# Attention and binary convolution: the xt loads regrouped in the head, and the residue of xt computed on GpSimd throughout

### Which function is being tuned?

```python
def _L0_conv_ref(x, w1, b1):            # x: (4, 256, 64, 64) f32, w1: (16, 256)
    xf = x.reshape(B, C, N)             # N = 4096
    f = jnp.einsum('kc,bcn->bkn', w1, xf) + b1[None, :, None]
    energy = jnp.einsum('bkn,bkm->bnm', f, f)
    attention = jax.nn.softmax(energy, axis=-1)
    out = jnp.einsum('bcm,bnm->bcn', xf, attention)
    return x + out.reshape(B, C, H, W) * 0.1

def _block(x, weights, gamma, beta):    # weights: (256, 256, 3, 3)
    a = _binary_act(x)                  # forward: sign(x)
    bw = _binarize_weights(weights)     # forward: mean(|w|) * sign(w)
    y = jax.lax.conv_general_dilated(a, bw, (1, 1), ((1, 1), (1, 1)), ...)
    yhat = (y - mean(y)) * rsqrt(var(y) + 1e-5)   # over batch and pixels
    return yhat * gamma[None, :, None, None] + beta[None, :, None, None] + x

x = _L0_conv_ref(x, L0_conv_w1, L0_conv_b1)
x = _block(x, L1_conv_weights, gamma, beta)
```

### Which lines change?

The residue of xt for the second to fourth images moves from VectorE to GpSimd, which now does it at the end of a step, after its cast of P. ScalarE still rounds these halves. In the head, no xt chunk is issued until all pieces of x and the rows f_rows(0, 0) and f_rows(0, 1) are; three chunks follow together, and the other five are issued in block t = -1, at g = 2, 4, 6, 8 and 10, where the kernel before issued two.

```diff
--- before.py
+++ after.py
@@ -341,29 +341,25 @@
             sp.dma_start(col[:], cols).then_inc(col_in, 16)
             for s in range(2, XP):
                 load_piece(s)
-            load_xt(0)
-            load_xt(1)
             f_rows(0, 0)
             for s in range(XP, SL):
                 load_piece(s)
             f_rows(0, 1)
-            load_xt(2)
-            load_xt(3)
-            f_rows(1, 0)
-            load_xt(4)
-            f_rows(1, 1)
+            for m in range(XB):
+                load_xt(m)
+            for h in range(2):
+                f_rows(1, h)
             scan_rows(1)
             for s in range(FU):
                 e_rows(s)
-            load_xt(5)
             load_res(0)
             for t in range(-1, NT):
                 b, q = divmod(t, CH)
                 for g in range(G):
                     if g == 1 and 0 <= t + 1 < NT:
                         energy_rows(t + 1)
-                    if t == -1 and g in (2, 3):
-                        load_xt(XG - 4 + g)
+                    if t == -1 and g in (2, 4, 6, 8, 10):
+                        load_xt(XB + g // 2 - 1)
                     if g == 7 and t >= 0:
                         load_r(t)
                     if g == 1 and t >= 2:
@@ -659,14 +655,6 @@
                 nc.vector.tensor_tensor(Pl[:, e % RP, :], P[:, e % 2, :], Ph[:, e % RP, :].bitcast(F32),
                                         ALU.subtract).then_inc(pl_done, 1)
 
-            def lower_x(h):
-                m, p = divmod(h, 2)
-                k = h % (2 * XG)
-                tiles = slice(2 * k, 2 * k + 2)
-                dve.wait_ge(xh_done, h + 1)
-                nc.vector.tensor_tensor(xl[:, tiles, :], landed[m % XB][:, 2 * p:2 * p + 2, :],
-                                        xh[:, tiles, :].bitcast(F32), ALU.subtract).then_inc(xl_done, 1)
-
             def scale_top(t, c):
                 dve.wait_ge(r_in, 16 * (t + 1))
                 if c == 0:
@@ -774,9 +762,6 @@
                     row_weights(t + 1)
                 if g == 10 and 0 <= t + 1 < NT:
                     row_sum(t + 1)
-                h = split_at(*divmod(n - 1, G))
-                if h is not None:
-                    lower_x(h)
                 if projected(t, g) is not None:
                     split_f(projected(t, g), None)
                 if t == NT - 2 and 9 <= g < 9 + 3 * CT:
@@ -798,8 +783,9 @@
                 m, p = divmod(h, 2)
                 k = h % (2 * XG)
                 tiles = slice(2 * k, 2 * k + 2)
-                pool.wait_ge(xt_in[m % XB], 16 * (m // XB + 1))
-                nc.gpsimd.tensor_copy(xh[:, tiles, :], landed[m % XB][:, 2 * p:2 * p + 2, :]).then_inc(xh_done, 1)
+                if m < XG:
+                    pool.wait_ge(xt_in[m % XB], 16 * (m // XB + 1))
+                    nc.gpsimd.tensor_copy(xh[:, tiles, :], landed[m % XB][:, 2 * p:2 * p + 2, :]).then_inc(xh_done, 1)
                 pool.wait_ge(xh_done, h + 1)
                 nc.gpsimd.tensor_tensor(xl[:, tiles, :], landed[m % XB][:, 2 * p:2 * p + 2, :],
                                         xh[:, tiles, :].bitcast(F32), ALU.subtract).then_inc(xl_done, 1)
@@ -842,6 +828,9 @@
                     join(t - 1, part // 4)
                 if part in (3, 5):
                     add_x(t - 1, part // 5)
+                h = split_at(*divmod(n - 1, G))
+                if h is not None:
+                    lower_x(h)
                 if t == NT - 2 and g == 4:
                     pool.wait_ge(f_filled, FJ * NB * FU)
                     for k in range(2):
```

### What did one profiled run look like?

The page is one execution under the profiler, slowest core; times in us unless marked ns, Lnnn a source line. Parts: engine busy times, 40 slices in busy tenths (PEclk is TensorE's granted clock), DMA queues, the critical chain, the costliest instruction groups (busy, mean ns, idle before and its releaser), DMA issues. The chain is left out here.

```text
span 1950.1 us, 39991 instructions
## 1 busy us (share of the span) xinstructions
PE 1886.0 (97%) x15232; PEld 1640.9 (84%) x15232; DVE 1581.6 (81%) x2187; ACT 1418.1 (73%) x2787; POOL 1157.9 (59%) x802
## 2 busy tenths in 40 slices
PE   6899999999999999999999999999999999999992
PEld 2798999998998999998999999999998999874440
DVE  7777777789987877889977877789878788858788
ACT  5777777778877777778777777788777777653335
POOL 5456655665655556665665656665655555559941
PEclk7899999999999999999999999999999999999996
DMA  7111211111112111122112110122110012235019
GB/s 224 32 43 58 64 32 43 32 65 64 66 43 64 58 41 41 32 73 92 56 52 70 32 38 22 42 75 65 32 32 31 32 33 79 102 115 227 1 43 388
DMA packets 57518, 133.37 MB, mean 68 GB/s; under 512 B 9840, under 2 KB 9840, under 8 KB 56432
## 3 DMA queue, kind: packets, MB, share of 16 engines
q1 hardware_dynamic: 57232, 130.71, 20.0%
q10 hardware_dynamic: 96, 0.10, 0.0%
HBM read 84.45 MB, written 33.62 MB: 61 GB/s over the span
## 5 line engine op out<-in xcount | busy, mean ns | idle before, releaser
L811 POOL CAST Ph<-P 128x1024 fp32r<-128x1024 f32 x496 | 736.0, 1484 | 667.3 <-ACT P L547 667.3
L649 DVE TENSOR_REDUCE nb<-scw 128x1 f32<-128x512 f32 (+1 forms) x988 | 681.4, 690 | 275.0 <-PE scw L436 269.2
L558 ACT ACTIVATE scw<-scw,nb 128x512 f32<-128x512 f32 (+1 forms) x988 | 655.8, 664 | 311.9 <-DVE nb L649 311.6
L454 PE MATMUL accb<-Ph,xh 64*128 64x512 f32 x2048 | 806.7, 394 | 1.3 <-ACT tb L568 1.3
L454 PE MATMUL acct<-Ph,xh 64*128 64x512 f32 x2048 | 803.0, 392 | 0.0
L454 PE MATMUL accb<-Ph,xl 64*128 64x512 f32 x2048 | 800.4, 391 | 0.0
L454 PE MATMUL acct<-Ph,xl 64*128 64x512 f32 x2048 | 796.5, 389 | 0.0
L659 DVE TENSOR_TENSOR Pl<-P,Ph 128x1024 fp32r<-128x1024 f32 x512 | 642.0, 1254 | 20.7 <-ACT Ph L552 15.9
L454 PE MATMUL acct<-Pl,xh 64*128 64x512 f32 x2048 | 635.7, 390 | 0.0
L454 PE MATMUL accb<-Pl,xh 64*128 64x512 f32 x2048 | 632.0, 388 | 0.0
L547 ACT ACTIVATE P<-ee 128x1024 f32<-128x1024 f32 x512 | 526.5, 1028 | 68.5 <-PE ee L427 51.3
(11 more groups left out here) (174 smaller groups left out, 1356.4 us busy)
## 6 DMA issues: line engine op xcount, KB each, us to landing
wk<-xt SPq DMA_DIRECT2D x32, 512.0 KB, 4.1
xres<-x SPq DMA_DIRECT2D x32, 512.0 KB, 3.8
x<-xres SPq DMA_DIRECT2D x32, 512.0 KB, 2.8
xr<-x SPq DMA_DIRECT2D x24, 512.0 KB, 8.7
out<-xr SPq DMA_DIRECT2D x24, 512.0 KB, 4.6
R<-rd SPq DMA_DIRECT2D x32, 256.0 KB, 3.1
xn<-x SPq DMA_DIRECT2D x16, 512.0 KB, 12.8
An<-x SPq DMA_DIRECT2D x12, 512.0 KB, 4.8
```

Of the source, the lines that this page charges most:

```text
L454: return pe.matmul(to[:, :], w[rows, g * GM + k, c * 128:(c + 1) * 128], p[rows, s, k * QC:(k + 1) * QC], start=g == 0 and i == 0, stop=g ...
L558: nc.scalar.activation(to, to, ACT.Exp, bias=nb[:, t % 2, w:w + 1], accum_out=bsum[:, t % 2, w:w + 1]).then_inc(bsum_done, 1)
L649: nc.vector.tensor_reduce(nb[:, t % 2, w:w + 1], of, AX.X, ALU.max, negate=True).then_inc(nmax_done, 1)
L811: nc.gpsimd.tensor_copy(Ph[:, e % RP, :], P[:, e % 2, :]).then_inc(ph_done, 1)
```

### How long did it take before?

| | us |
|---|---|
| Time, median of 3 runs | 1952.06 (1951.98 to 1954.84) |
| The profiled execution, its own time | 1951.98 |
| Its span in the profile | 1950.1 |
| TensorE busy (matmuls) | 1886.0 (97%) |
| TensorE weight loads | 1640.9 (84%) |
| VectorE busy | 1581.6 (81%) |
| ScalarE busy | 1418.1 (73%) |
| GpSimd busy | 1157.9 (59%) |

### What was predicted before the run?

The prediction took TensorE to bound nearly all of the kernel. Residue -0.3 us and head +1.5 us gave +1.2 us in all, to 1953.2 us, range 1949.8 to 1957.5 us.

### Did it help?

New time over old: 1.0052, so slower.

The kernel after takes 1961.44 us (median of 6 runs, 1960.3 to 1963.61) against 1952.02 us for the one before: ratio 1.0052, 95% interval 1.0036 to 1.0068. By the medians it is slower by 9.4 us, and above the range of the prediction. The profiled execution spans 1958.2 us, that of before 1950.1 us.

A forecast was written before the change was run, and what follows sets the result against it.

The forecast's parts named there:

- The step on the residue: Later images: moving 48 subtractions from VectorE to GpSimd, where the wait for P swallows them, was counted at -0.3 us.
- the 1.4 us in which TensorE is idle: Three image changes: TensorE idles 0.51, 0.43 and 0.47 us, so relieving VectorE can return at most 1.4 us together.
- The step on the head: Head: later xt chunks delay Ph, while sooner rows of f help the first scan; net +1.5 us.
- One term: Head: fourth chunk issued perhaps at 37 us, landing near 43; ten halves end near 62, Ph complete near 63.
- The microsecond that the sooner rows of f were to give back: Head: f_rows(0, 0) no longer shares the queues with two chunks, so the first scan may begin 1 us sooner.
- The strongest way to the other side: Head: fourth chunk lands only at 47 us, later loads wait, attention starts 5 to 6 us late, 1958 us; slower 0.18.
- the loads that wait in SyncE's queue ahead of the shift rows: Head: the last load waits for ten halves, near 50.5 us; shift_rows(0) behind it may come a microsecond or two late.

### Why was the prediction wrong?

**The main cause.** The change costs 9.4 us (ratio 1.0052), in two parts that add up: with the new load order alone the kernel was 4.7 us slower than before (ratio 1.0021), with the residue of the later images on GpSimd alone 4.5 us (ratio 1.0019). The head, the time up to the first attention steps, pays because GpSimd gets its fourth chunk of xt, the transposed image, at 45.0 us and has ten halves of 1.9 us to do from there (a half is the cast and the subtraction of half a chunk) before it casts the first Ph. The image changes, the steps in which one image gives way to the next and the residue of xt is made, pay because GpSimd's subtraction and VectorE's own, which makes Pl (the rest of the exponential P over its rounded part Ph), hold each other up: Pl took 1.47 us on average beside it and 1.30 us before. The forecast was +1.2 us, within the noise.

**The step on the residue had the wrong sign: it said that GpSimd's wait for P would swallow the subtractions, -0.3 us.** It took GpSimd's free time as the only thing to check. The free time was there: with memsets of the same length in place of the subtractions, the first image change was as short as with no work at all (104.06 against 104.04 us), and the kernel took 3.7 us less than before (ratio 0.998). A step takes 3.3 us there (100 us for 853 matmuls, 28 to a step) and not 3.4 as the forecast had it, which does not matter here. What was missed is the other engine. The timelines of VectorE, GpSimd and ScalarE in the kernel after, ahead of the longest step of its first image change (the tenth step of the second image):

```profile
519.07 2.30 DVE L655 TENSOR_TENSOR Pl<-P,Ph 128x1024 fp32r<-128x1024 f32 x1 [0.34 <-POOL Ph L797]
521.30 1.27 DVE L645 TENSOR_REDUCE nb<-scw 128x1 f32<-128x512 f32 x2
...
519.00 1.29 POOL L790 TENSOR_TENSOR xl<-wk,xh 128x512 fp32r<-128x512 f32 x1
520.24 2.03 POOL L797 CAST Ph<-P 128x1024 fp32r<-128x1024 f32 x1
...
522.01 0.66 ACT L554 ACTIVATE scw<-scw,nb 128x512 f32<-128x512 f32 x1 [2.15 <-DVE nb L645]
...
522.21 0.39 PE L450 MATMUL acct<-Pl,xh 64*128 64x512 f32 x1
522.84 0.50 PE L432 MATMUL scw<-T,U 48*128 48x512 f32 x1 [0.23 <-ACT scw L554]
```

The same place in the kernel before, VectorE and GpSimd:

```profile
513.75 1.22 DVE L659 TENSOR_TENSOR Pl<-P,Ph 128x1024 fp32r<-128x1024 f32 x1
514.88 1.28 DVE L649 TENSOR_REDUCE nb<-scw 128x1 f32<-128x512 f32 x2
...
513.88 1.99 POOL L811 CAST Ph<-P 128x1024 fp32r<-128x1024 f32 x1 [1.50 <-ACT P L547]
```

Pl takes 2.30 us instead of 1.22: about its own 1.22 us and the 1.2 us that GpSimd's subtraction still had to go. The cast of Ph behind it takes 2.03 us, where a cast alone takes 1.04; but a cast beside Pl took 1.99 us before as well, so what is new is the longer Pl. The row maximum (`nb`) stands behind Pl on VectorE, so it comes late; ScalarE's exponential of the scan waits 2.15 us for it, and TensorE, in order, waits for the freed scan bank. That step took 4.45 us in place of 3.72 before and 3.23 in steady state. The Trainium skill, page "SBUF — State Buffer", section "SBUF: two separate sides", states that GpSimd and VectorE share a port pair as an exclusive lock held for a whole instruction, where a VectorE operation with two SBUF inputs collides only with a GpSimd operation that reads SBUF. The trace agrees in both halves: with a reading neighbour Pl took 1.47 us on average in the window from 440 to 540 us, with a writing one 1.21 us.

**What VectorE could gain was bounded wrongly: by the 1.4 us in which TensorE is idle.** With the subtraction of the later images left out altogether, the three image changes got 3.7 us shorter. The idle time of TensorE in the profile understates its loss, since the matmuls overlap in it: each is shown 0.39 us long, though one starts about every 0.12 us. Above, the scan matmul starts 0.63 us behind the one before it, some 0.5 us late, and only 0.23 us of this show as idle. The window of the first image change without that subtraction shows it by the count of matmuls:

```profile
440.00:540.00 100.00, 99.82 (x864) 96.47 (x862) 80.74 (x115) 84.03 (x177) 58.53 (x58) 1.00 0.24 79
```

It starts 864, against 853 before and 842 with the subtraction on GpSimd. So by the lengths of the image changes, in one trace each, the subtraction costs about 3.7 us on VectorE and 7.5 us on GpSimd, and the move costs the difference, 3.8 us; timed over ten runs the move alone cost 4.5 us. The 3.7 us on VectorE are not borne out by the whole time: without the subtraction the kernel was 2.0 us faster (ratio 0.9991, 0.9982 to 1.0001), with the memsets 3.7 us.

**The step on the head had the mechanism and was mis-sized: +1.5 us forecast, 4.7 us measured with the head alone (4.1 us by the ratio).** That the fourth chunk, behind the energy rows in SyncE's program order, would set the end was right: with two chunks issued ahead instead, the attention began at 59.89 us rather than 64.84 us and the kernel took what it took before (ratio 1.0007, 0.9995 to 1.0018). One term was short. The chunk was issued at 38.6 us, not 37, and begun on at 45.0 us, not 43; ten halves of 1.9 us then ended at 64.0 us, not 62, and the first attention matmul started 3.0 us late. The microsecond that the sooner rows of f were to give back was more in its place and worth nothing at the end: the first scan began at 16.59 us and not at 19.34, but the attention waited for Ph.

The other term was not in the sum at all: the first step took 6.81 us in place of 4.72, 2.1 us more. It has two causes. The first is the late Ph again, seen in what stands behind it up to the first scan matmul, in the kernel after:

```profile
65.05 2.02 DVE L655 TENSOR_TENSOR Pl<-P,Ph 128x1024 fp32r<-128x1024 f32 x1 [3.60 <-POOL Ph L797]
...
67.71 0.66 ACT L554 ACTIVATE scw<-scw,nb 128x512 f32<-128x512 f32 x1 [5.22 <-DVE nb L645]
...
68.54 0.79 PE L432 MATMUL scw<-T,U 48*128 48x512 f32 x1 [0.19 <-ACT scw L554]
```

and in the kernel before:

```profile
60.30 1.22 DVE L659 TENSOR_TENSOR Pl<-P,Ph 128x1024 fp32r<-128x1024 f32 x1
...
64.62 0.62 PE L436 MATMUL scw<-T,U 48*128 48x512 f32 x1
```

Pl now waits 3.60 us for Ph, the row maximum stands behind Pl, and ScalarE waits 5.22 us for that; the scan matmul starts 3.5 us after the first attention matmul. Before, Pl had been made ahead, and the scan matmul started 2.6 us after. So 0.9 us go this way, at half clock in both kernels. The other 1.2 us are the clock. The windows around the first step show what was granted; first before, then after (the clock is the third value from the end, 0.50 being 1.2 GHz and 1.00 2.4 GHz):

```profile
62.30:65.40 3.10, 3.10 (x18) 2.41 (x18) 1.94 (x3) 2.21 (x5) 1.23 (x2) 0.52 0.02 5
65.60:68.00 2.40, 2.40 (x24) 2.01 (x22) 1.40 (x3) 1.77 (x4) 0.00 (x0) 1.00 0.00 0
```

```profile
65.30:71.60 6.30, 6.11 (x26) 3.94 (x28) 4.76 (x5) 3.14 (x7) 1.75 (x2) 0.50 0.00 0
71.90:75.00 3.10, 3.10 (x30) 2.63 (x28) 2.42 (x3) 2.14 (x4) 1.60 (x1) 1.00 0.00 0
```

Before, the full clock was granted 3.2 us after the attention started; after, 6.5 us. In the half-clock stretch TensorE starts 26 matmuls in 6.3 us, at full clock 30 in 3.1. In the time ahead of it TensorE had also been less busy: 3.77 of the 7.0 us before 65.0, as against 3.63 of the 4.3 us before 62.3. How late the clock comes looks like in part the luck of one execution: with the head alone the same 3.5 us passed up to the scan matmul, but the clock came at 68.2 us and the first step took 5.43 us.

**The strongest way to the other side was the right kind, and given too little chance.** It was a fourth chunk that lands at 47 us and an attention that starts 5 to 6 us late, 1958 us. With the new load order alone the kernel took 1957.9 us, but that the two agree is partly luck: GpSimd began on the chunk at 44.75 us, the attention started 2.8 us late, and 0.7 us more were lost in the first step. The forecast had nothing for the residue on this side. The prediction also named the loads that wait in SyncE's queue ahead of the shift rows. That wait was there: the shift rows were issued at 53.06 us instead of 51.62 and the first energy matmul came at 56.97 instead of 55.48. But it was not the last wait: in the kernel after TensorE still waited 1.7 us for Ph. With the last load put behind the shift rows the time was no better (ratio 1.0031, 1.0018 to 1.0044) and TensorE waited 3.7 us for Ph. In that run the load of the seventh chunk still held the shift rows up, so what the queue would cost by itself with GpSimd's data in time was not measured.

### What carries over to other kernels?

Free time on the engine that receives work is not enough: look at what runs beside it. A GpSimd operation that reads SBUF, placed beside VectorE's operations with two SBUF inputs, lengthened VectorE's (Pl 1.47 us in place of 1.30), and whatever stood behind them in VectorE's order paid. Price the value of relief by the count of matmuls in the stage, not by TensorE's idle time. In a head whose loads feed an engine with a long serial job (here 16 halves of 1.9 us), find the chunk behind which it will run dry and add the remaining job to its landing; here ten halves from 45.0 us gave 64.0, and Ph started at 63.98 us.

### What did the runs show of the hardware?

- A subtraction of GpSimd (128x512, fp32) lasted 1.27 us alone and up to 2.28 us beside VectorE's; Pl on VectorE (128x1024) lasted 1.22 us alone and 2.30 us beside it; a memset of 128x900 lasted 0.85 us and one of 128x512 0.52 us and did not lengthen Pl (1.21 us).
- The full clock of TensorE came 2.4 to 7.8 us after the first attention matmul in the eight profiled kernels, and of two kernels with the same load order in the head the first step differed by 1.4 us with it.
- The start of the attention moved by 2.9 us between profiled runs with the load order of before (61.63, 62.06, 62.13, 64.51 us), which is as much as the head's effect in a single look; only repeated timing or a measure within the stage settles parts of this size.
